# First operands of an attention block placed by selection matmuls, and the order of preparation and end rewritten

## Chip, cores and metric

The kernel runs on one core of a Trainium2 chip. The metric is the device time of one execution in microseconds (us), as the median of the runs. Engines are named as in the profile: PE (TensorE; PEld are its weight loads), DVE (VectorE), ACT (ScalarE), POOL (GpSimd) and SP (SyncE, which here issues nearly all DMAs).

## What is computed

One transformer layer over x of 2048 tokens by 128 features, 16 heads of 8, float32. Cut to what matters:

```python
h = layernorm(x) * (1 + ca) + sa
v = log_map(h)            # norms of h[1:], clip to +-8, sqrt, log; scales each token by a factor
q, k, vv = v @ Wq.T, v @ Wk.T, v @ Wv.T
g = metric(h)             # tanh(tanh((h - mu) @ W1.T + b1) @ W2.T + b2) * 0.1 + eta, by feature
sc = einsum('bhqd,bhkd->bhqk', q * g, k) / sqrt(8)
out = einsum('bhqk,bhkd->bhqd', softmax(sc), vv) @ Wo.T
x = x + ga * project(project(mu) + out * 0.1)
x = x + gb * (silu(h2 @ wg.T) * (h2 @ wu.T)) @ wd.T      # h2 = layernorm(x) * (1 + cb) + sb
```

## The kernel before, in words

Features lie on partitions, tokens along the free axis, in four blocks of 512 (`NB`, `BT`), each of four tiles of 128 tokens.

**Preparation.** After layer norm, PE transposes each block (`metric_T`), ACT copies it out (`copy_hT`), and DVE clips and squares it (`clip`, `square`). PE sums the squares of a tile by a one-column matmul (`norms`, L629). A chain of small DVE and ACT instructions (roots, a logarithm) makes the factor of each token (`fac`) and its time part (`dv0`). PE puts the latter into rows (`time_row`, L634) and spreads the factors over partitions (`factors`, L642), and DVE multiplies (L1056, `v_sb`). From there come keys (`k_of`, L648), queries (`q_of`, L669, multiplied by the metric `g_fm` of the block in `queries`, L1062) and values (`v_of`, L682, copied into `V_op` by `values`, L1109). The metric takes `metric1` (L600, two matmuls, tanh) and `metric2` (L613).

**Operands of the scores.** Keys and queries are split into three bf16 parts (`k_hi`, `k_mid`, `k_lo` and the same for q). The product of a head's scores needs its 8 features in 9 combinations of parts: 72 rows, and a 73rd (`SHIFT_ROW`) that takes an upper bound from the query's side and ones from the key's. So parts are stored to memory (`store_k`, L275; L300) and loaded back with a pattern that repeats them (`load_k`, L279; `load_q`, L286; `load_shift`, L295) into `K_op` and `Q_op`, where the key features of a head lie together. The bound needs the largest norm of a key over all blocks: squares (`k_square`), `nk`, `k_max` (L1079, L1084), `bound` (L501, ACT), `shift` (L1092). SP issues these DMAs in the order of its program. Of blocks 2 and 3 POOL stores the keys (L408). `Q_first` and `K_first[b]` are the semaphores of the loads for the first four heads (group 0), `Q_rest` and `K_loaded[g]` those of the other heads. 

**Blocks.** For each block of queries there are 64 steps (`STEPS`): 4 groups of heads by 16 key tiles. `score` (L756) makes two halves of two heads each into a ring of three PSUM slots; ACT takes the exponential of each half (L535); `product` (L773) multiplies the probabilities of the step two before by `V_op`, with a column of ones for the sum. In block 0 `later` puts the metric, queries and norms of blocks 1 to 3 between steps, in the steps that `M1_AT`, `M2_AT`, `Q_AT` and `NQ_AT` name; in blocks 1 to 3 the tail of the block before stands there (output projection, transposition, gate, up, down).

**End.** The last block's tail has nothing beside it: POOL makes two powers (L399), PE waits for the second (`epow_out`), issues warming matmuls (`keep_warm`, L689: 128x512 of ones, whose result nobody reads), transposes h2 (L788), ACT copies, and after gate, up and down DVE adds four tiles into `y` (L1320). SP stores `y` (L334), waits for its landing (L375) and for a flag, and branches on it: the second pass over the blocks (p = 1) is taken only if a sum of exponentials is out of range. It isn't with these inputs.

Warming matmuls also stand in the preparation: 3 after `norms`, 4 after `time_row`, 4 ahead of the first score.

## Time and profile before

| | |
|---|---|
| median of 3 runs | 585.8 us (585.29 to 588.24) |
| profiled execution | 587.03 us |
| its span | 585.2 us |
| preparation, to the first score | 57.8 us |
| four blocks, to the last exponential | 57.8 to 552.6 us |
| end | 552.6 to 585.2 us |
| mean granted clock of PE | 0.973 |

The time of an execution has a little beside the span (1.8 us in the profiled one). A granted clock (PEclk) of 1.00 is 2.4 GHz, 0.50 is 1.2 GHz. A float32 matmul has two records. Where starts overlap, a record's duration is longer than the distance to the next: the chain of waits gives the distances.

### The profile page before, as it was taken

The numbers are of one execution on the slowest core, as the hardware profiler recorded it, in microseconds if no ns is written. First come the engines' busy times: TensorE is split into PE (matmuls) and PEld (weight loads), VectorE is DVE, ScalarE is ACT, GpSimd is POOL, SyncE is SP. The second block draws the span as 40 slices with busy tenths as digits, with TensorE's granted clock in tenths as the row PEclk, the third lists the DMA queues.
The fourth block names the chain that finished last, engine by engine and source line by source line (L and its number), as shares of the span: only waits on it lengthen the run. The fifth ranks groups of instructions, "written<-read, shape, count | busy, mean of one in ns | idle before, by whom it ended". The sixth has DMA issues, their size and how long they took to land.

```text
span 585.2 us, 16099 instructions
## 1 busy us (share of the span) xinstructions
PE 550.1 (94%) x7318; PEld 251.7 (43%) x7318; DVE 154.7 (26%) x396; ACT 515.5 (88%) x583; POOL 17.8 (3%) x22
## 2 busy tenths in 40 slices
PE   2896999999999999999999999999999999999855
PEld 2553344554543333445543433455533334555322
DVE  6368005252460440010003500100006201000363
ACT  4444899999999999999999999999999999999711
POOL 2000000000000010000000100000001000000010
PEclk9978799999999999999999999999999999999978
DMA  6003672010310300000012100000100000001000
GB/s 192 4 1 124 183 201 74 1 33 7 110 30 1 91 5 10 2 10 2 3 46 52 43 10 2 10 2 3 46 10 4 8 4 4 8 2 51 17 0 24
DMA packets 13772, 20.92 MB, mean 36 GB/s; under 512 B 2043, under 2 KB 10363, under 8 KB 13411
## 3 DMA queue, kind: packets, MB, share of 16 engines
q1 hardware_dynamic: 12851, 17.48, 11.3%
q0 software_dynamic: 560, 1.97, 1.0%
q8 instruction: 59, 0.97, 0.7%
q10 hardware_dynamic: 288, 0.40, 0.2%
q14 instruction: 14, 0.11, 0.1%
HBM read 13.41 MB, written 4.19 MB: 30 GB/s over the span
## 4 chain that ended last, share of the span: by engine, by line
PE 80%; ACT 13%; DVE 3%; DMA 2%; SPq 1%; issue 1%; POOL 0%; DVEq 0%
PE ps L756 33%; PE ps L773 32%; ACT probs L535 12%; PE ps L682 8%; PE ps L689 1%; DMA probs<-x_dram 1%; PE ps L629 1%; PE ps L634 1%; PE ps L600 1%; PE ps L642 1%; DMA q_scr<-arena 1%; POOL small L399 0%; DMA Q_op<-wmod_sb 0%; ACT Q_op L436 0%; PE ps L613 0%
## 5 line engine op out<-in xcount | busy, mean ns | idle before, releaser
L535 ACT ACTIVATE probs<-ps 128x1024 f32<-128x1024 f32 x512 | 478.0, 1127 | 14.1 <-PE ps L756 12.5
L756 PE MATMUL ps<-Q_op,K_op 73*32 73x512 bf16 x4096 | 291.0, 382 | 1.3 <-DMA Q_op<-wmod_sb 1.0
L773 PE MATMUL ps<-probs,V_op 128*32 128x512 f32 x2048 | 273.0, 595 | 1.2 <-ACT probs L535 0.8
L756 PEld LDWEIGHTS ps<-Q_op,K_op 73*32 73x32 bf16 x4096 | 125.2, 96 | 220.6 <-issue 120.2
L773 PEld LDWEIGHTS ps<-probs,V_op 128*32 128x32 f32 x2048 | 71.8, 111 | 48.5 <-ACT probs L535 6.6
L1182 DVE COPY O_sb<-ps 128x512 f32<-128x512 f32 x16 | 11.1, 691 | 134.5 <-PE ps L773 134.5
L1305 DVE SCALAR_TENSOR_TENSOR arena<-arena,ps 128x512 f32<-128x512 f32 x12 | 8.3, 688 | 59.2 <-ACT arena L553 59.2
L1311 DVE TENSOR_TENSOR arena<-ps,arena 128x512 f32<-128x512 f32 x12 | 8.3, 692 | 55.5 <-PE ps L682 55.4
L1019 DVE TENSOR_SCALAR arena<-arena,cols 128x512 f32<-128x512 f32 x4 | 1.9, 486 | 59.6 <-ACT arena L448 59.6
L399 POOL TENSOR_TENSOR small<-small,half 128x4 f32<-128x4 f32 x4 | 5.5, 1384 | 392.4 <-DVE small L1275 392.4
L689 PE MATMUL ps<-ones_bf 128*128 128x512 bf16 x18 | 8.6, 625 | 8.8 <-POOL small L399 6.5
L1231 DVE RECIPROCAL arena<-arena 128x512 f32<-128x512 f32 (+1 forms) x4 | 13.4, 3352 | 0.1
L682 PE MATMUL ps<-wd_f,arena 128*32 128x128 f32 x384 | 13.2, 272 | 0.0
L682 PEld LDWEIGHTS ps<-wd_f,arena 128*32 128x32 f32 x384 | 11.6, 109 | 2.2 <-issue 0.6
L682 PE MATMUL ps<-arena,wg_f 128*32 128x512 f32 x96 | 12.6, 593 | 0.0
L682 PE MATMUL ps<-arena,wu_f 128*32 128x512 f32 x96 | 12.6, 592 | 0.0
L682 PE MATMUL ps<-Q_op,w_sb 128*32 128x512 f32 x96 | 12.6, 592 | 0.0
L547 ACT ACTIVATE arena<-ps,mod_cols 128x512 f32<-128x512 f32 x4 | 3.5, 871 | 10.1 <-PE ps L788 10.1
L1325 DVE TENSOR_TENSOR arena<-ps,arena 128x512 f32<-128x512 f32 x3 | 2.1, 692 | 35.2 <-PE ps L682 35.2
L553 ACT ACTIVATE arena<-ps 128x512 f32<-128x512 f32 x12 | 8.1, 678 | 3.4 <-PE ps L682 3.4
L452 ACT ACTIVATE small<-small 128x16 f32<-128x16 f32 x4 | 0.9, 216 | 10.6 <-DVE small L970 6.1
L1149 DVE RECIPROCAL O_sb<-arena 16x512 f32<-16x512 f32 x3 | 10.0, 3341 | 0.1
(178 smaller groups left out, 250.3 us busy)
## 6 DMA issues: line engine op xcount, KB each, us to landing
K_op<-k_scr SPq DMA_DIRECT2D x16, 288.0 KB
Q_op<-q_scr SPq DMA_DIRECT2D x9, 384.0 KB
arena<-O_sb SPq DMA_DIRECT2D x120, 16.0 KB
q_scr<-arena POOLq DMA_DIRECT2D x3, 384.0 KB, 3.0
probs<-x_dram SPq DMA_DIRECT2D x4, 256.0 KB, 5.0
x_res<-x_dram SPq DMA_DIRECT2D x4, 256.0 KB, 3.4
out_dram<-arena SPq DMA_DIRECT2D x4, 256.0 KB, 2.4
Q_op<-q_scr SPq DMA_DIRECT2D x3, 288.0 KB
```

The costliest lines, as they stand in the source:

```text
L535: act.activation(probs[:, 2 * ring(Bk, p, j) + half_, :], slot_bank(slot(Bk, p, u)), ACT.Exp)\
L553: act.activation(th[m], from_bank, ACT.Tanh, scale=0.5).then_inc(S["gate_th"], 1)
L600: pe.matmul(bank(4 + m), w1_sb[:, P * m:P * (m + 1)], hT[:, b, :], start=True, stop=True)\
L682: ins = pe.matmul(to[CW * c:CW * (c + 1), :], weights[:, CW * c:CW * (c + 1)], moving, start=start, stop=stop, tile_position=(0, CW * c))
L689: ins = pe.matmul(to, ones_bf[:, 0:P], ones_bf[:, 0:BT], start=True, stop=True)
L756: ins = pe.matmul(slot_bank(slot(Bk, p, u))[CW * c:CW * (c + 1), i, :], K_op[0:rows, kt // TPB, h, at_k:at_k + CW], Q_op[0:rows, at_q:at_q ...
L773: ins = pe.matmul(O_bank[32 * i:32 * (i + 1), :], V_op[:, kt, VW * h:VW * h + 32], probs[:, 2 * ring(Bk, p, j) + i // 2, BT * (i % 2):BT * ...
L1149: vec.did(dve.reciprocal(shift_f[b], root_b))
L1182: dve.tensor_copy(O_sb[:, g, :], O_bank).then_inc(S["o_evac"], 1)
L1231: c.did(dve.reciprocal(rec_T[rows, :], rec_T[rows, :]))
L1305: dve.scalar_tensor_tensor(gl[m], th[m], 1.0, gates, ALU.add, ALU.mult).then_inc(S["gated"], 1)
L1311: dve.tensor_tensor(hid[:, m, :], ups, gl[m], ALU.mult).then_inc(S["glu_done"], 1)
```

## The change

- **Selection.** POOL builds bf16 matrices of zeros and ones (`pick_k`, `pick_q`, `pick_s`) from the identity. For block 0 and each of the four heads of group 0, PE multiplies the three parts of k, accumulating, into the 72 rows of `K_op`, and those of q and the shift row into the 73 rows of `Q_op` (`make_k`, `make_q`, `make_shift`). ACT and DVE copy them from PSUM (`made_k`, `made_q`). The loads of these operands go away; the others keep going through memory, with the shift of the other 12 heads as a DMA of its own.
- **Order of the preparation.** All transpositions first, then `metric1`, norms, `metric2`; `tanh2` after the logarithm on ACT; `fac` doesn't wait for the row copies; the factor batches are mixed with key and query products. Squares of key blocks 2 and 3 move to DVE, behind copies by ACT (`k_copy`), and DVE makes the high parts of keys 1 to 3.
- **Values in block 0.** `v_of` of block b stands after the scores of step 0, 2, 4 or 6; `product` waits for the copied values. The ring of PSUM slots starts one further.
- **Warming matmuls.** 7 before the transpositions, 4 after `metric2`, 3 after `time_row`, none ahead of the first score; at the end 12 after the projection, 6 between the powers, 3 (were 5) after them.
- **End.** The last `y` is stored in two halves, and SP waits for them behind the flag's branch.

```diff
+V_AT = (0, 2, 4, 6)
 M1_AT, M2_AT, Q_AT, NQ_AT = ((7, 10), (21, 24), (35, 38)), (13, 27, 41), (16, 30, 44), (19, 33, 47)
...
+        pick = probs[:, 5, :].bitcast(BF16)
+        KC, QC = SHIFT_ROW, SHIFT_ROW + 2
+        pick_k = pick[:, 0:GH * PARTS * KC].rearrange("p (h a c) -> p h a c", h=GH, a=PARTS)
+        pick_q = pick[:, GH * PARTS * KC:GH * PARTS * (KC + QC)].rearrange("p (h a c) -> p h a c", h=GH, a=PARTS)
+        pick_s = pick[0:H, GH * PARTS * (KC + QC):GH * PARTS * (KC + QC) + GH * QC].rearrange("p (h c) -> p h c", h=GH)
+        K_MADE, Q_MADE = (5, 7, 2, 3), (0, 1, 5, 7)
...
-            return (u + 2 * STEPS * Bk) % 3 if p == 0 else u % 3
+            return (u + 1 + 2 * STEPS * Bk) % 3 if p == 0 else u % 3
...
-                if n == 0:
-                    sp.wait_ge(k_st[0], 16 * PARTS)
-                    load_k(0, 0, K_first[0])
-            sp.wait_ge(q_st[0], 16 * PARTS)
-            load_q(0, 0, Q_first, 0, GH)
-            sp.wait_ge(S["shift_ready"], 1)
-            load_shift(0, 0, Q_first, 0)
             store_k(1)
             sp.wait_ge(k_st[1], 16 * PARTS)
             load_k(0, 1, K_first[1])
             for b in range(2, NB):
                 sp.wait_ge(k_st[b], 16)
                 load_k(0, b, K_first[b])
+            sp.wait_ge(q_st[0], 16 * PARTS)
+            sp.wait_ge(S["shift_ready"], 1)
             load_q(0, 0, Q_rest, GH, H)
+            sp.dma_start(Q_op[SHIFT_ROW:SHIFT_ROW + 1, GH * BT:H * BT], shift_bf[0][GH:H, :]).then_inc(Q_rest, 16)
+            sp.wait_ge(k_st[0], 16 * PARTS)
             for g in range(1, NG):
...
-                store(NB * (p + 1) - 1)
-                sp.wait_ge(S["y_stored"], 16 * NB * (p + 1) + 1)
+                sp.wait_ge(S["y_half"], p + 1)
+                sp.dma_start(ot[:, NT - TPB:NT - 2, :], y[:, 0:2, :]).then_inc(S["y_stored"], 16)
+                sp.wait_ge(S["y_ready"], NB * (p + 1))
+                sp.dma_start(ot[:, NT - 2:NT, :], y[:, 2:TPB, :]).then_inc(S["last_stored"], 16)
...
+            sp.wait_ge(S["y_stored"], 16 * NB + 1)
+            sp.wait_ge(S["last_stored"], 16)
...
+            pool.memset(probs[:, 5, :], 0.0).then_inc(S["pick_zero"], 1)
+            pool.wait_ge(S["pick_zero"], 1)
+            by_head = ident_sb.rearrange("p (i h) -> p h i", h=H)[:, 0:GH, :]
+            for n in range(PARTS):
+                at_k = pick_k[:, :, n, PARTS * DH * n:PARTS * DH * (n + 1)].rearrange("p h (i s) -> p h i s", s=PARTS)
+                pool.tensor_copy(at_k, by_head.unsqueeze(3).to_broadcast([P, GH, DH, PARTS]))\
+                    .then_inc(S["pick_ready"], 1)
+                for a in range(PARTS):
+                    at_q = pick_q[:, :, n, PARTS * DH * a:PARTS * DH * (a + 1)].rearrange("p h (i s) -> p h i s", s=PARTS)
+                    pool.tensor_copy(at_q[:, :, :, n], by_head).then_inc(S["pick_ready"], 1)
+            pool.tensor_copy(pick_s[:, :, SHIFT_ROW], ident_sb[0:H, 0:GH]).then_inc(S["pick_ready"], 1)
...
-            copy_hT(0)
-            copy_hT(1)
+            for b in range(NB):
+                copy_hT(b)
             tanh1(0, 0)
-            copy_hT(2)
             tanh1(0, 1)
-            copy_hT(3)
-            act.wait_ge(S["clipped"], 1)
-            act.activation(squares[0], vT[:, 0, :], ACT.Square).then_inc(S["sq_act"], 1)
-            tanh2(0)
             act.activation(kmax[:, 6:7], half[:, 0:1], ACT.Sqrt)
...
-                act.activation(vT[0:1, b, :], bank(6)[32 * b:32 * b + 1, :], ACT.Identity).then_inc(S["rows_act"], 1)
+                act.activation(vT[0:1, b, :], bank(4)[32 * b:32 * b + 1, :], ACT.Identity).then_inc(S["rows_act"], 1)
+            tanh2(0)
             act.activation(kmax[:, 7:8], half[:, 0:1], ACT.Sqrt)
...
-            k_high(0)
+            act.activation(k_parts[0][:, 0, :], bank(0), ACT.Identity).then_inc(S["k_hi"], 1)
+            q_split1()
             k_square(1)
-            q_split1()
             act.wait_ge(S["k_res"], 1)
             act.activation(k_parts[0][:, 1, :], rks[0], ACT.Identity).then_inc(S["k_mid"], 1)
-            k_square(2)
+            k_copy(2)
             act.wait_ge(S["q_res"], 1)
             act.activation(q_parts[0][:, 1, :], rqs[0], ACT.Identity).then_inc(S["q_mid"], 1)
+            k_copy(3)
             act.activation(sqq[:, :], g_fm[:, 0, :], ACT.Square).then_inc(S["q_sq"], 1)
-            k_square(3)
-            k_high(1)
+            made_k(0)
+            made_k(1)
+            k_copy(1)
             bound()
             act.activation(silu_c[:, 1:2], c_c, ACT.Exp).then_inc(S["exp_table"], 1)
-            k_high(2)
-            k_high(3)
+            made_q(1)
+            made_k(3)
+            made_q(3)
...
+            def make_k(h):
+                to = bank(K_MADE[h])[0:SHIFT_ROW, :]
+                if h == 0:
+                    pe.wait_ge(S["pick_ready"], PARTS * (PARTS + 1) + 1)
+                elif h == 1:
+                    pe.wait_ge(S["q_f"], 1)
+                elif h == 2:
+                    pe.wait_ge(S["k_copied"], 1)
+                else:
+                    pe.wait_ge(S["k_copied"], 2)
+                for a, part in enumerate(("k_hi", "k_mid", "k_lo")):
+                    pe.wait_ge(S[part], 1)
+                    ins = pe.matmul(to, pick_k[:, h, a, :], k_parts[0][:, a, :], start=a == 0, stop=a == PARTS - 1)
+                ins.then_inc(S["kop_ps"], 1)
...
+            def make_q(h):
+                to = bank(Q_MADE[h])[0:SHIFT_ROW + 1, :]
+                if h == 0:
+                    pe.wait_ge(S["k_res"], 1)
+                    pe.wait_ge(S["k_sq"], 1)
+                elif h == 1:
+                    pe.wait_ge(S["k_copied"], 3)
+                else:
+                    pe.wait_ge(S["kop_act"], h - 1)
+                for n, part in enumerate(("q_hi", "q_mid", "q_lo")):
+                    pe.wait_ge(S[part], 1)
+                    pe.matmul(to, pick_q[:, h, n, 0:SHIFT_ROW + 1], q_parts[0][:, n, :], start=n == 0, stop=False)
+
+            def make_shift(h):
+                pe.wait_ge(S["shift_ready"], 1)
+                pe.matmul(bank(Q_MADE[h])[0:SHIFT_ROW + 1, :], pick_s[:, h, 0:SHIFT_ROW + 1], shift_bf[0],
+                          start=False, stop=True).then_inc(S["qop_ps"], 1)
+
             def v_of(b):
-                if b >= 2:
-                    pe.wait_ge(S["v_done"], b - 1)
-                elif b:
-                    pe.wait_ge(S["q_f"], 1)
+                pe.wait_ge(*((S["v_done"], b) if b else (S["qop_act"], 2)))
...
+            pe.wait_ge(S["ones_bf_ready"], 1)
+            keep_warm(7, bank(5))
+            for b in range(NB):
+                metric_T(b)
+            for m in range(MH):
+                metric1(0, m)
             for b in range(NB):
                 norms(b)
-            keep_warm(3, bank(5))
-            pe.wait_ge(S["m2_sb"], 1)
+            metric2(0)
+            keep_warm(4, bank(5))
             pe.wait_ge(S["dv_ready"], 1)
             for b in range(NB):
                 time_row(b)
-            keep_warm(4, bank(5))
+            keep_warm(3, bank(5))
             pe.wait_ge(S["hT_sb"], NB)
             pe.wait_ge(S["fac_ready"], 1)
-            for b in range(NB):
-                factors(b)
+            factors(0)
+            factors(1)
             k_of(0)
+            factors(2)
             q_of(0)
+            factors(3)
             k_of(1)
             pe.wait_ge(S["hs_ready"], 1)
             pe.wait_ge(S["zero_ready"], 1)
+            pe.wait_ge(S["rows_act"], 2)
             nk(0)
             k_of(2)
             k_of(3)
             nk(1)
+            make_k(0)
+            make_k(1)
             nk(2)
+            nk(3)
             nq(0)
-            nk(3)
-            for b in range(NB):
-                v_of(b)
+            make_q(0)
+            make_q(1)
+            make_k(2)
+            make_k(3)
+            make_shift(0)
+            make_shift(1)
+            make_q(2)
+            make_q(3)
+            make_shift(2)
+            make_shift(3)
...
+                if j in V_AT:
+                    v_of(V_AT.index(j))
...
+                if start and j == 0:
+                    if half_ == 0:
+                        pe.wait_ge(S["kop_act"], 3)
+                        pe.wait_ge(S["kop_dve"], 1)
+                    pe.wait_ge(S["qop_dve"], half_ + 1)
+                    pe.wait_ge(S["qop_act"], half_ + 1)
+                    if half_:
+                        pe.wait_ge(S["nk_done"], 1)
+                elif start and half_ == 0 and g == 0 and kt % TPB == 0:
                     pe.wait_ge(K_first[kt // TPB], 16)
-                    if kt == 0:
-                        pe.wait_ge(Q_first, 16 * QUERY_LOADS)
                 if start and half_ == 0 and g and kt == 0:
                     pe.wait_ge(K_loaded[g], 16 * NB)
-                    pe.wait_ge(Q_rest, 16 * PARTS)
+                    pe.wait_ge(Q_rest, 16 * (PARTS + 1))
...
+                if isinstance(Bk, int) and Bk == 0 and g == 0 and kt % TPB == 0:
+                    pe.wait_ge(S["v_done"], kt // TPB + 1)
...
+                keep_warm(12, bank(5))
+                pe.wait_ge(S["epow_out"], 2 * last + 1)
+                keep_warm(6, bank(5))
                 pe.wait_ge(S["epow_out"], 2 * (last + 1))
-                keep_warm(5, bank(5))
+                keep_warm(3, bank(5))
...
-            pe.wait_ge(S["q_f"], 1)
-            pe.wait_ge(S["v_done"], NB)
-            keep_warm(4, M_bank)
-            for done, n in (("v_sb", NB), ("k_sq", NB), ("k_hi", NB), ("k_res", NB), ("nk_done", 1), ("bound", 1)):
+            for done, n in (("v_sb", NB), ("bound", 1)):
                 pe.wait_ge(S[done], n)
...
-            clip(1)
-            square(1)
-            clip(2)
-            square(2)
-            clip(3)
-            square(3)
+            for b in range(NB):
+                clip(b)
+                square(b)
...
-            for b in range(2):
-                dve.wait_ge(S["rows_ps"], b + 1)
-                vec.did(dve.tensor_copy(vT[0:1, b, :], bank(6)[32 * b:32 * b + 1, :]))
             vec.after()
             dve.wait_ge(S["ln_out"], 1)
             dve.scalar_tensor_tensor(fac, ln_u, 0.001, fac, ALU.max, ALU.mult).then_inc(S["fac_ready"], 1)
             for b in range(NB):
+                if b < 2:
+                    dve.wait_ge(S["rows_ps"], b + 1)
+                    vec.did(dve.tensor_copy(vT[0:1, b, :], bank(4)[32 * b:32 * b + 1, :]))
+                    vec.after()
+                else:
+                    dve.wait_ge(S["rows_act"], b - 1)
+                if b == 2:
+                    metric(0)
                 dve.wait_ge(S["fac_ps"], b + 1)
-                if b >= 2:
-                    dve.wait_ge(S["rows_act"], b - 1)
                 dve.tensor_tensor(vT[:, b, :], vT[:, b, :], bank(b), ALU.mult).then_inc(S["v_sb"], 1)
...
@@ -1158,21 +1260,29 @@
             k_rest(0)
             queries_rest(0)
             k_low(0)
+            k_square(2)
             queries_low(0)
+            k_square(3)
             k_max()
+            shift(0)
+            made_q(0)
+            made_k(2)
+            made_q(2)
+            k_high(1)
+            k_rest(1)
+            k_middle(1)
+            k_low(1)
             dve.wait_ge(S["ones_ready"], 1)
             values(0)
-            shift(0)
             values(1)
-            k_rest(1)
-            k_middle(1)
-            values(2)
-            k_low(1)
-            values(3)
+            k_high(2)
             k_rest(2)
-            k_rest(3)
             k_middle(2)
             k_low(2)
+            values(2)
+            values(3)
+            k_high(3)
+            k_rest(3)
             k_middle(3)
             k_low(3)
...
                                                     ALU.add)
-                            if t < TPB - 1:
+                            if t == 1:
+                                ins.then_inc(S["y_half"], 1)
+                            elif t < TPB - 1:
                                 c.did(ins)
```

Two places where the order moves. PE in the preparation, before (L594 transpositions, L600 and L613 the metric, L629 norms, L689 warming, L634 time rows):

```order
L594 MATMUL ps<-fixed_sb,arena 128x128 x4
L600 MATMUL ps<-Q_op,w_sb 128x512 x2
L594 MATMUL ps<-fixed_sb,arena 128x128 x12
L613 MATMUL ps<-Q_op,w_sb 128x512 x2
L629 MATMUL ps<-mod_cols,arena 128x1 x16
L689 MATMUL ps<-ones_bf 128x512 x3
L634 MATMUL ps<-fixed_sb,small 1x128 x16
```

and after (L741 warming, L624 transpositions, L630 and L643 the metric, L653 norms, L658 time rows):

```order
L741 MATMUL ps<-ones_bf 128x512 x7
L624 MATMUL ps<-fixed_sb,arena 128x128 x16
L630 MATMUL ps<-Q_op,w_sb 128x512 x2
L653 MATMUL ps<-mod_cols,arena 128x1 x16
L643 MATMUL ps<-Q_op,w_sb 128x512 x2
L741 MATMUL ps<-ones_bf 128x512 x4
L658 MATMUL ps<-fixed_sb,small 1x128 x16
```

The norms stand ahead of the second metric product. SP behind the start's loads, before:

```order
L275 DMA k_scr<-arena 128x512 x3
L300 DMA q_scr<-arena 128x512
L279 DMA K_op<-k_scr 72x1x2048
L300 DMA q_scr<-arena 128x512 x2
L286 DMA Q_op<-q_scr 24x1x2048 x3
L295 DMA Q_op<-wmod_sb 1x16x512
L275 DMA k_scr<-arena 128x512 x3
L279 DMA K_op<-k_scr 72x1x2048 x3
L286 DMA Q_op<-q_scr 24x1x6144 x3
L279 DMA K_op<-k_scr 72x1x2048 x12
```

and after:

```order
L283 DMA k_scr<-arena 128x512 x3
L308 DMA q_scr<-arena 128x512 x3
L283 DMA k_scr<-arena 128x512 x3
L287 DMA K_op<-k_scr 72x1x2048 x3
L294 DMA Q_op<-q_scr 24x1x6144 x3
L318 DMA Q_op<-wmod_sb 1x12x512
L287 DMA K_op<-k_scr 72x1x2048 x12
```

One K load, three Q loads and the old shift load are gone; the loads for the other heads still stand behind the three of key blocks 1 to 3, each of which waits for its store.

## Rows read from the trace of the kernel before

**Rows 1.** The page, part 1: busy us, share of the span, instructions.
```profile
PE 550.1 (94%) x7318; PEld 251.7 (43%) x7318; DVE 154.7 (26%) x396; ACT 515.5 (88%) x583; POOL 17.8 (3%) x22
```

**Rows 2.** The chain of waits from 13 to 62 us: start us, us, what.
```profile
13.81 1.10 PE ps L594 x4
...
15.77 3.78 PE ps L600 x4
...
23.09 1.98 PE ps L613 x4
25.08 4.38 PE ps L629 x32
...
31.70 4.30 PE ps L634 x29
...
37.81 3.57 PE ps L642 x32
...
46.47 1.72 DMA k_scr<-arena
...
49.64 3.55 DMA q_scr<-arena
...
57.82 4.46 PE ps L756 x40
```

**Rows 3.** The timeline, 29 to 50 us: start us, us, engine line op out<-in xcount [idle before <-releaser].
```profile
29.48 0.17 DVE L1012 TENSOR_SCALAR small<-ps 128x16 f32<-128x16 f32 x1 [4.58 <-PE ps L629]
...
33.91 0.25 DVE L1045 RECIPROCAL small<-small 128x16 f32<-128x16 f32 x1
...
43.21 0.69 DVE L1062 TENSOR_TENSOR arena<-ps,arena 128x512 f32<-128x512 f32 x1 [1.10 <-PE ps L669]
...
47.70 2.13 PE L682 MATMUL ps<-w_att_sb,arena 128*32 128x128 f32 x64
48.12 0.69 DVE L1079 TENSOR_REDUCE kmax<-ps 128x1 f32<-128x512 f32 x1 [0.76 <-PE ps L662]
...
49.61 0.68 ACT L501 ACTIVATE O_sb<-ps,kmax 16x512 f32<-16x512 f32 x1 [1.49 <-DVE kmax L1084]
```

**Rows 4.** Stretches: us, busy (x instructions), PEclk, DMA share, GB/s; the first of L629 alone.
```profile
24.90:27.50 2.60, 2.58 (x24) 2.58 (x23) 0.99 0.00 0
...
27.50:37.60 10.10, 9.15 (x49) 5.45 (x49) 5.49 (x25) 4.28 (x8) 0.00 (x0) 0.50 0.01 2
...
54.60:64.90 10.30, 8.95 (x64) 3.03 (x68) 3.43 (x7) 4.71 (x6) 1.69 (x2) 0.51 0.62 204
```

**Rows 5.** Timeline of the DMA issues of POOL and SP, and two stretches, as before.
```profile
57.62 1.69 POOL L408 DMA_DIRECT2D k_scr<-arena  x2 [47.69 <-DVE arena L1103]
...
60.81 0.77 SPq L279 DMA_DIRECT2D K_op<-k_scr  x1
...
64.07 0.75 SPq L279 DMA_DIRECT2D K_op<-k_scr  x1
...
64.86:78.60 13.74, 13.74 (x189) 5.63 (x184) 0.00 (x0) 13.50 (x15) 0.00 (x0) 1.00 0.65 170
...
48.21:52.30 4.09, 3.41 (x117) 2.88 (x110) 3.93 (x16) 2.66 (x5) 0.00 (x0) 1.00 0.44 140
```

**Rows 6.** The chain of waits in the first block and at the last block's end.
```profile
67.13 0.86 PE ps L773 x6
...
85.69 1.72 PE ps L682 x14
...
538.78 13.86 ACT probs L535 x15
```

**Rows 7.** The timeline near 566 us, and the landing of the last store.
```profile
566.08 1.11 DVE L1295 TENSOR_SCALAR arena<-arena,mv,small 128x128 f32<-128x128 f32 x4 [1.13 <-POOL small L399]
...
566.10 2.31 PE L689 MATMUL ps<-ones_bf 128*128 128x512 bf16 x5 [6.54 <-POOL small L399]
...
out_dram<-arena SPq DMA_DIRECT2D x1, 256.0 KB, 2.3
```

71 lines of the change are left out of this document (44 added, 27 removed).

## Prediction, made before the changed kernel ran

> **What bounds the kernel now.** The busy shares come first: TensorE works 94% of the span and ScalarE 88% [rows 1], so the 64 steps of a block can hardly be shortened by an edit that adds no engine. The chain of waits then says where the span isn't a block: from 0 to 57.8 us it is preparation, 57.8 to 553 the blocks, and the last 32 us the end. In the preparation the chain [rows 2] passes through the transposition of block 0, its two metric products (3.78 us, though four records of the same form take 1.98 later, at L613), the norms (to 29.5), the time rows, the factors (from 37.8), the first keys and queries, and then DMA pieces: the keys' store (1.72 us), the queries' store (3.55 us) and the loads of the first operands, until the first score at 57.8. From the last cast of k to the first score TensorE does only work that has to be done somewhere (values) or nothing. So the preparation is bound by single waits, the first 47 steps of block 0 by TensorE (a product 0.86 us, two halves of scores 0.86 us, the later metric work between them) and plain steps by ScalarE, at 13.86 us for 15 exponentials, 0.92 each [rows 6]. Last I read the granted clock: it stood at the lower level, 1.2 GHz, from 27.5 to 37.6 and again from 54.6 to 64.9 us [rows 4]. It fell the first time after one-column matmuls and the second time after TensorE had stood idle.
>
> **The change, part by part, in the time of the profiled execution.**
>
> *Transpositions first, norms before the second metric product.* TensorE starts its transpositions at 13.8 as before. Seven warming matmuls ahead of them fill a gap that was idle (10.6 to 13.8), at most 3.0 us at the lower level's 0.43 us each: they cost nothing, and are there to remove the doubled price of the metric products. With 16 transpositions in a row the last copy hT ends near 17.2, and four pairs of clip and square at 1.24 us follow each other from 15.3, to 20.2 (0.43 and 0.69 us in the rows, with 0.12 between). The two metric products take 1.7 us from 16.2, then the 32 norm records at 0.11 us (24 of them ran in 2.6 us before the clock fell [rows 4]) take 3.5: norms done at **21.4 against 29.48** [rows 2, 3], 8.1 us earlier. If the first metric products still cost 3.78 us, it is 23.5.
>
> *From the norms to the first queries.* The roots and logarithm keep their chain: fac is ready 4.7 us after the norms (29.48 to 34.2 in the rows [rows 3]), now 26.1, and doesn't wait for row copies any more. TensorE has metric product 2 (1.7), four warming matmuls (0.9) and then the time rows, from 24.0. I price these at the 4.30 us that they took at 1.2 GHz, so 28.3; at the higher level they could be 3.2. Three warming matmuls (0.65), two factor batches at 0.89 (3.57 for four), the first key product 0.86, a third batch, the query product, the fourth, and the second key product (31.6, 32.5, 33.4, 34.3, 35.1). Two table loads, for tanh and for the root, now stand on ScalarE between Ln and the key squares, beside the factors; they end near 32. DVE's last v product ends at 35.0, the queries are multiplied at **35.8 against 43.9** [rows 3].
>
> *Selection instead of memory.* Removed for group 0 of block 0: one K load, three Q loads, one shift load, behind the two stores of the chain. Added: 12 selection matmuls for keys, 12 for queries, 4 for shifts. The nearest rows price one at 0.215 us (16 scores in four column groups, 0.86) to 0.43 (at the lower clock); I take 0.215, so 6.0 us in all, most of it in waits for k_lo (38.4) and the norms' maximum. Eight evacuations of 72 or 73 rows: the rows have 0.69 us for DVE and 0.68 for ScalarE from PSUM at 512 columns, whatever the rows of the tile [rows 3]; I take these, shared between the two engines. Behind them the chain is: maximum of the key norms, started when the fourth norm product is there, at 40.8 (DVE squares of two blocks 1.4 us stand ahead), 1.4 us for it as before (48.12 to 49.5), the bound 0.7 and the shift 0.45 to 43.4, the shift matmuls, queries 2 and 3 made to 45.6, their shifts 46.0, their evacuations 46.7. First half of step 0 at **46.1 against 57.8**, 11.7 us earlier, second half at 46.8. The pool engine's 14 small casts and one memset are done by 16 us at its row-like 0.2 to 0.9 us, 20 us ahead of their reader; if they were late every us would show at once.
>
> *Values in block 0.* Four batches, 64 records in 2.13 us for two [rows 3], are 0.9 us each between the first steps: 3.6 us on TensorE where it is the bound. So this part is no gain, it only is not ahead of step 0. It has a second price: the later blocks' keys still go through memory, and now DVE splits them behind values. Step 16 comes, at full clock, after 32 halves (13.8), 14 products (12.1), values 3.6, metric work 3.4 (1.72 for a pair [rows 6]), 0.7 for the late second half and first exponentials, and 1.0 for key block 1: its low part is ready at 49.0, stored by 50.8 (1.72), landed 4.0 later at 54.8 (the first K load was issued at 48.21 and its bytes flowed until 52.3 [rows 5]), while step 4 asks at 53.8. That makes 34.6, thus 80.7. Key block 3 waits for the last values (62.7), four DVE instructions (2.2), and the pool queue's store: 57.62 to 60.81 was 3.2 us for the first of them, 5.6 for the second, which shared the queues [rows 5]. I take 3.2, as nothing is beside it now: load issued at 68.2, the rest of the queries at 69.0, plus 0.6 for the separate shift row. What stands behind, 2.36 MB with group 1's keys, took 13.7 us at 170 GB/s [rows 5]. Group 1 is there at 83.3: **step 16 waits 2.6 us** and starts at 83.3 against 90.66. Of 11.7 us won, 7.3 remain. From there block 0 and the others are instruction by instruction as before.
>
> A rule of the Trainium skill speaks to this term: DMA: Bandwidth & Descriptors, Specifications, gives about 358 GB/s per core between memory and chip. By it the 2.36 MB are an estimated 6.6 us, group 1 is there at 76 and step 16 doesn't wait; the sum would be 572.9 or so. The trace's 170 GB/s with the DMA engines 65% busy speaks against it.
>
> *The end.* The five warming matmuls ran from 566.10 at the lower level's 0.43 us, and so held the last transposition until 568.2, a microsecond after its data (DVE's h2 at 567.2) [rows 7]. With 12 and 6 matmuls in the idle time and three ahead, transposition starts at 567.2, at the higher level takes 0.43 instead of 0.85, and ScalarE's copy starts at 567.9, where it was 569.3: **1.4 us**, or 0.8 if the clock still falls. The 12 end at 562.2, before their next wait ends (563.0), so they hold nothing. The last store (issued 579.09, landed 2.3 later [rows 7]) is in two halves, and SP no longer waits for it before the flag branch. 3.8 us lie between landing and the span's end; the branch is in them. Bounds 0 and 2.3 (all of the landing hidden); I take **1.5**. For the halves' size alone I count nothing.
>
> The same page (section Anatomy of one DMA) has a fixed part of about 2 us and bytes over 436 GB/s. That is an estimate of 0.3 us for half of 256 KB less, and no more.
>
> **Sum.** 7.3 + 1.4 + 1.5 = 10.2 us. The profiled execution took 587.0 (span 585.2), so it would be 576.8; the median of the runs shown is 1.2 lower, 585.8, and becomes **575.6**. Half a per cent, what a measurement of this kernel can tell from no change, is 2.9 us.
>
> **Rivals.**
> - *Group 1 is in time* (pool's store as quick as 3.2 and the load faster than 170 GB/s without the old loads beside it). No wait at step 16: 2.6 less, 573.0; with the time rows at the higher clock 571.9. For it: its rate is a mean over a start beside the old third load. Against: the load of key block 3 stands ahead now too. 0.22.
> - *The end gives nothing*: the landing path is needed anyway and the clock falls between the warming groups. 575.6 + 2.9 = 578.5. For it: the branch could be fetched only at the end. 0.12.
> - *The lower clock covers one more stretch*, in factors and key products or over the first steps, as in rows 4: 10 us at half rate cost up to 5.1 us. 580.7. For it: one-column and one-row matmuls remain, and the four warming ones before the loop are gone. Against: by my times TensorE has no idle gap over 2 us after 36. 0.15.
> - *Change that isn't one*: pool's store takes 5.6 us or the maximum chain is longer, and one of the last two as well; -2.4 and -5.1 leave 2.7 or less of gain: 583 to 588. 0.05.
> - *Slower*: the lower clock stays on through block 0. A us of it costs 0.5. The gain is used up after 20 us, a loss of 0.5% needs 26; at 36 us it is 575.6 + 18 = 593.6. For it: in the old start even scores one after the other took from 57.8 to 64.9 to get the clock back. Against: no stretch longer than 10.3 us. 0.04.
>
> **Numbers.** My forecast (step 16 waits 1 to 5 us) has 0.42. Its own bounds are 573.5 and 578.5 (the pool store at 5.6 makes it 578.0). With the rival above and those at 578.5 and 580.7 inside, the range is 571.0 to 581.5. Faster by over 0.5% (below 582.9): 0.42 + 0.22 + 0.12 + 0.15 = 0.91; same 0.05; slower 0.04.
>
> **What would show it.** Norms read by DVE near 21.4; time rows over by 28.3 or sooner; first queries near 35.8; first score near 46 and its second half 0.7 later; no DMA into K_op or Q_op before the second key block's; four value batches in steps 0 to 6; a wait of TensorE for K_op loads at step 16 of 2 to 3 us, with its start near 83.3; ScalarE's last h2 copy 1.4 us nearer to the last exponential; 1.5 us less between last store and span's end. The prediction is wrong if the first score is later than 50, if step 16 doesn't wait or waits over 5 us, or if the clock is low in steps 0 to 16.

## The result, and the profile after

| | before | changed |
|---|---|---|
| median of 20 runs each | 585.79 us (584.54 to 588.24) | 583.67 us (581.25 to 588.10) |
| profiled execution, its span | 587.03, 585.2 us | 583.64, 581.8 us |
| mean granted clock of PE | 0.973 | 0.985 |

The ratio is 0.9956 (95% interval 0.9940 to 0.9971): 0.44% faster, 2.6 us, which by the bound of the prediction (0.5%) is no change. Forecast were 575.6 us and a range of 571.0 to 581.5. The two profiled executions, beside each other:

| | before | predicted | changed |
|---|---|---|---|
| norms read by DVE | 29.48 | 21.4 | 21.69 |
| queries multiplied, end | 43.90 | 35.8 | 35.98 |
| first score | 57.82 | 46.1 | 45.88 |
| step 16 starts | 90.66 | 83.3 | 86.82 |
| group 0's sums copied (L1182, now L1292) | 94.98 | 7.3 earlier | 94.20 |
| last sums copied | 553.82 | 7.3 earlier | 552.97 |
| last sums to the copy of h2 | 15.48 | 14.1 | 14.13 |
| y to the span's end | 7.02 | 5.5 | 5.83 |

So the preparation came out within 0.3 us, and of the 11.9 us won at the first score 0.8 are left when group 0's sums are copied. From there nothing changes up to the last sums. The end gives 1.35 and 1.2 us. 0.8, 1.35 and 1.2 are the 3.4 us between the spans.

Lines of DVE's and PE's timeline answer to [rows 3] (start us, us, then as there): the norms are read at 21.69, the queries multiplied by 35.98, and the halves of the first score start at 45.88 and 46.67.

```profile
21.69 0.17 DVE L1089 TENSOR_SCALAR small<-ps 128x16 f32<-128x16 f32 x1 [1.62 <-PE ps L653]
...
35.30 0.68 DVE L1142 TENSOR_TENSOR arena<-ps,arena 128x512 f32<-128x512 f32 x1
...
45.88 0.62 PE L835 MATMUL ps<-Q_op,K_op 73*32 73x512 bf16 x8
46.67 0.61 PE L835 MATMUL ps<-Q_op,K_op 73*32 73x512 bf16 x8 [0.18 <-DVE Q_op L1186]
```

The loss stands in PE's timeline at step 16 of the changed kernel. Before, scores (L756) and products (L773) followed each other there without a gap. Step 16 is the second half of the record at 90.23, as eight score matmuls take 0.43 us:

```profile
89.37 1.06 PE L773 MATMUL ps<-probs,V_op 128*32 128x512 f32 x8
90.23 1.06 PE L756 MATMUL ps<-Q_op,K_op 73*32 73x512 bf16 x16
91.10 1.06 PE L773 MATMUL ps<-probs,V_op 128*32 128x512 f32 x8
...
94.98 0.68 DVE L1182 COPY O_sb<-ps 128x512 f32<-128x512 f32 x1
```

In the changed kernel:

```profile
79.67 1.04 PE L854 MATMUL ps<-probs,V_op 128*32 128x512 f32 x8
80.53 0.61 PE L835 MATMUL ps<-Q_op,K_op 73*32 73x512 bf16 x8
86.82 1.04 PE L835 MATMUL ps<-Q_op,K_op 73*32 73x512 bf16 x8 [5.68 <-DMA K_op<-k_scr]
87.64 1.92 PE L854 MATMUL ps<-probs,V_op 128*32 128x512 f32 x8
...
94.20 0.69 DVE L1292 COPY O_sb<-ps 128x512 f32<-128x512 f32 x1 [0.43 <-PE ps L854]
```

PE is idle for 5.68 us, and behind the gap a product takes 1.92 us and not 1.04. The granted clock says why, as in [rows 4] (us, PE busy, PEclk, DMA share, GB/s). The first of two stretches is the second metric product, right behind the 32 norm records; the second begins inside the idle gap.

```profile
21.90:25.10 3.20, 3.19 (x4) 0.50 0.02 5
83.50:93.80 10.30, 6.98 (x48) 0.52 0.78 196
```

From step 16's start to the copy of group 0's sums are 7.38 us where before there were 4.32: the lower clock costs 3.06 behind the wait.

What releases step 16 is read from the chain of waits (start us, us, what), the counterpart of [rows 5]:

```profile
61.80 0.68 DVE V_op L1211 x3
62.48 0.34 DVE arena L1195
...
64.03 0.70 DVE arena L1205
64.74 0.30 issue
65.04 2.96 DMA k_scr<-arena
...
68.02 0.75 SPq L287
...
68.89 0.65 SPq L294
...
74.77 12.00 DMA K_op<-k_scr
86.77 0.04 issue
86.82 1.04 PE ps L835 x7
```

The last values, key block 3's split behind them, its store by the pool engine (2.96 us), SP's requests for key block 3 (68.02) and the rest of the queries (68.89): each is within 0.3 us of its forecast. The landing is not. From 68.89 to 86.77 are 17.9 us, where 13.7 and 0.6 were taken. The mean rate in this time was the 170 GB/s of [rows 5], the bytes were more than the 2.36 MB of the prediction:

```profile
DMA packets 715, 3.04 MB, mean 170 GB/s; under 512 B 114, under 2 KB 126, under 8 KB 641
```

At the end the counterpart of [rows 7]: the last transposition is no longer held and runs at the higher clock, and the last store is two DMAs.

```profile
566.40 0.66 PE L869 MATMUL ps<-fixed_sb,arena 128*128 128x128 f32 x4 [0.33 <-DVE arena L1405]
...
567.10 0.78 ACT L577 ACTIVATE arena<-ps,mod_cols 128x512 f32<-128x512 f32 x1 [8.72 <-PE ps L869]
...
576.49 0.39 SPq L374 DMA_DIRECT2D out_dram<-arena  x1
576.92 0.47 SPq L376 DMA_DIRECT2D out_dram<-arena  x1
```

### The profile page after: what moved, and what is told of

The parts are those of the page before. It is cut to its first block, busy times and chain, and to the rows that moved or that the text cites. A ratio compares the mean times of both kernels' runs of the same rounds, so it can differ in the third digit from the quotient of the medians.

```text
span 581.8 us, 16228 instructions
## 1 busy us (share of the span) xinstructions
PE 554.8 (95%) x7363; PEld 248.9 (43%) x7365; DVE 160.4 (28%) x405; ACT 518.8 (89%) x586; POOL 21.3 (4%) x36
## 4 chain that ended last, share of the span: by engine, by line
PE 76%; ACT 13%; DMA 4%; DVE 4%; SPq 1%; issue 1%; POOL 0%; DVEq 0%
PE ps L835 32%; PE ps L854 31%; ACT probs L565 12%; PE ps L734 8%; DMA K_op<-k_scr 3%; DMA k_scr<-arena 1%; DMA probs<-x_dram 1%; SPq L287 1%; PE ps L666 1%; PE ps L653 1%; PE ps L643 1%; PE ps L700 0%; ACT arena L577 0%; PE ps L624 0%; DVE stat L1037 0%
## 5 line engine op out<-in xcount | busy, mean ns | idle before, releaser
L835 PEld LDWEIGHTS ps<-Q_op,K_op 73*32 73x32 bf16 x4096 | 122.3, 96 | 227.8 <-issue 120.6
L1292 DVE COPY O_sb<-ps 128x512 f32<-128x512 f32 x16 | 11.1, 691 | 134.6 <-PE ps L854 134.6
L741 PE MATMUL ps<-ones_bf 128*128 128x512 bf16 x35 | 10.2, 431 | 2.7 <-POOL small L410 2.4
L1339 DVE TENSOR_SCALAR arena<-arena 128x512 f32<-128x512 f32 (+1 forms) x4 | 1.7, 426 | 29.6 <-DMA arena<-O_sb 29.6
```

What stands on the lines that cost most here:

```text
L741: ins = pe.matmul(to, ones_bf[:, 0:P], ones_bf[:, 0:BT], start=True, stop=True)
L835: ins = pe.matmul(slot_bank(slot(Bk, p, u))[CW * c:CW * (c + 1), i, :], K_op[0:rows, kt // TPB, h, at_k:at_k + CW], Q_op[0:rows, at_q:at_q ...
L1292: dve.tensor_copy(O_sb[:, g, :], O_bank).then_inc(S["o_evac"], 1)
```

## Experiments

Theory W, formed from this profile: what is missing was lost at step 16, to the late load and to the clock that fell in the idle. All kernels are the changed one with one edit, unless said otherwise. A ratio is that to the kernel before, measured beside the run, so ratios compare better than medians. "Sums" is the start of group 0's copy in the profiled execution (94.20 in the changed kernel).

| run | median us | ratio, 95% | longest wait of PE for K_op | sums |
|---|---|---|---|---|
| e1_early | 582.97 | 0.9944 (0.9925 to 0.9964) | 5.1, step 8 | 93.30 |
| e2_warm | 581.95 | 0.9922 (0.9891 to 0.9952) | 0.5, 5.3 filled | 91.80 |
| e3_hold | 582.62 | 0.9935 (0.9906 to 0.9964) | 4.0, step 16 | 93.86 |
| e5_spread | 576.80 | 0.9849 (0.9816 to 0.9881) | 1.1, step 12 | 85.74 |
| e9_keys3 | 576.15 | 0.9827 (0.9804 to 0.9851) | 1.1, step 4 | 85.29 |
| e6_norms | 583.23 | 0.9948 (0.9925 to 0.9972) | 7.5, step 16 | 95.43 |
| e8_both | 574.79 | 0.9819 (0.9785 to 0.9853) | 1.4, step 12 | 84.09 |
| e10_keys3n | 574.07 | 0.9799 (0.9778 to 0.9819) | 1.4, step 4 | 84.86 |
| e13_q12 | 583.13 | 0.9934 (0.9899 to 0.9969) | 3.4, step 16 | 91.44 |
| e14_k8 | 585.00 | 0.9979 (0.9954 to 1.0004) | 5.7, step 16 | 92.66 |

**All of it in front (e1_early).**

```diff
             load_k(0, 1, K_first[1])
...
+            load_q(0, 0, Q_rest, GH, H)
+            sp.dma_start(Q_op[SHIFT_ROW:SHIFT_ROW + 1, GH * BT:H * BT], shift_bf[0][GH:H, :]).then_inc(Q_rest, 16)
...
+            load_k(1, 0, K_loaded[1])
+            load_k(1, 1, K_loaded[1])
             for b in range(2, NB):
...
                 load_k(0, b, K_first[b])
+                load_k(1, b, K_loaded[1])
...
```

The loads shown are gone from their old place behind key block 3's.

> The changed kernel with one edit: the queries' remaining heads, their shift row and group 1's keys of blocks 0 and 1 are asked for right behind the first load of key block 1, when SP's queue has nothing to do, and group 1's keys of block 2 and 3 right behind group 0's of the same block. Theory W (all that was won and is missing was lost at step 16, as its operands landed 5.7 us late and the idle TensorE then ran 10.3 us at 1.2 GHz, 5.1 us): behind the last store only 3 loads of 288 KB are left, 0.88 MB or 5.2 us at the 170 GB/s of the changed kernel's trace, so group 1 lands near 75, step 16 starts near 81 without a wait, the granted clock stays high, and the time is 583.7 - 5.7 - 5.1 = 573 (571.5 to 575). Rival C (the clock falls there by itself, wait or not): no wait, but 1.2 GHz between 83 and 94; 578. Rival D (block 0 is held by something else behind step 16, as DVE's metric chain): no wait, high clock, but the group's sums are evacuated less than 3 us earlier; 580 to 583.

Step 16 no longer waits, but the time hardly moves: the 573 of theory W failed here. The chain of waits shows a wait that had not been priced:

```profile
55.79 0.70 DVE arena L1208
56.49 0.29 issue
56.79 8.99 DMA k_scr<-arena
65.79 4.53 DMA K_op<-k_scr
70.32 0.04 issue
70.36 1.04 PE ps L838 x8
```

The store of key block 2 took 9.0 us behind 1440 KB of loads, step 8 waited 5.1 us for it and for the load behind it, and the score behind the gap (L838, 1.04 us for x8) runs at 1.2 GHz: the same loss at another step.

**The wait filled (e2_warm).** `keep_warm(24, ...)` ahead of step 16's wait, into the bank of its scores.

> The changed kernel with 24 warming matmuls (512 columns each, into the bank that the next scores write) between TensorE's last work before step 16 and its wait for group 1. 24 by 0.215 us are 5.2 us of the 5.7 idle. Theory W: step 16 still starts near 86.8, but with the granted clock high, so that the 10.3 us at half rate (5.1 us) are not paid: 578.5 (577 to 580). Rival C (the clock falls there by itself): still 1.2 GHz for some 10 us, 583.7. Rival E (the clock costs nothing, as ScalarE's exponentials at 0.92 us a pair of scores are the bound of those steps): the clock is high but the time is 582.5 to 583.7.

Stretches from the filled wait on, as above (us, PE busy, PEclk, DMA share, GB/s):

```profile
80.00:85.00 5.00, 5.00 (x49) 1.00 0.80 196
85.00:90.00 5.00, 5.00 (x44) 1.00 0.78 197
90.00:95.00 5.00, 4.78 (x68) 1.00 0.76 193
```

The clock is 1.00 up to the sums. From step 16's start (87.55) to the sums are 4.25 us, against 7.38: 3.1 us are the clock's, not 5.1. Of the 10.3 us at half rate that the expectation counted in full, the first 3.3 lie in the idle gap, and the 6.6 us of work from 86.82 to 93.4, where the changed kernel's clock rose again, can lose half at most. The ratio falls by 0.0034, 2.0 us, with intervals that overlap, and the median stays above theory W's 577 to 580. So it is the trace, not the time, that speaks against rivals C and E: the clock does not fall by itself, and it does cost.

**Nothing behind (e3_hold).** `sp.wait_ge(K_loaded[1], 16 * NB)` ahead of groups 2 and 3.

> The changed kernel, but SP asks for the keys of groups 2 and 3 only once group 1's have landed. It tells apart why group 1 took 17.9 us from the first request for queries to landing, where 13.7 were predicted. In the changed kernel 3.04 MB flowed in that time at 170 GB/s, where group 1 and the queries are 2.36 MB from the last key block on. Theory O (group 2's and 3's pieces overtake it, as 16 DMA engines do not keep step): with nothing behind, only 2.0 to 2.36 MB flow, 12 to 14 us, and group 1 lands at 81 to 83.5; step 16 waits 0 to 2.5 us, the clock may stay high: 575 to 579. Theory R (the rate of these loads itself is the limit, 139 GB/s in the first ten us, whoever stands behind): lands at 85.5 to 87, step 16 waits as long, clock low: 583 to 584.

Group 1 landed at 86.74, 16.3 us after the first request for queries (70.47). In programs with the changed kernel's loads this time was 17.9 us (its own), 18.1 (e7_oldend), 19.4 (e6_norms) and at most 17.5 (e2_warm, where the wait is filled). The bytes of that time:

```profile
DMA packets 542, 2.40 MB, mean 148 GB/s; under 512 B 96, under 2 KB 108, under 8 KB 468
```

So both theories hold in part. 0.64 MB of groups 2 and 3 do overtake (3.04 against 2.40 MB), but they take little from group 1: alone it gets 148 GB/s, not 170. The 1.6 us between 17.9 and 16.3 come from one execution each, and the programs with unchanged loads differ by as much.

**The loads spread (e5_spread).**

```diff
             load_k(0, 1, K_first[1])
...
+            load_q_part(0)
             for b in range(2, NB):
...
                 load_k(0, b, K_first[b])
+                if b == 2:
...
+                    load_q_part(1)
+                    load_q_part(2)
```

> The changed kernel with the load of the queries' other 12 heads split over the gaps of block 0's key chain: one part (288 KB) behind the load of key block 1, two parts and the shift row behind that of key block 2, so that 576 KB less than in the run with all of it in front stand ahead of key block 2's store, and behind key block 3's own load only group 1's keys are left, 1.18 MB. Theory W (step 16 late by 5.7 us of loads, and the clock's fall behind it): the 2.4 MB that took 16.3 us in the run that held groups 2 and 3 (148 GB/s) become 1.47 MB, 10 us from key block 3's load at 69.2, so group 1 lands near 80 and step 16 starts near 81 without a wait; key block 3's store may be 1 us later, so up to 1.5 us of wait at step 12. No lower clock in block 0: 583.7 - 5.7 - 5.1 = 573 (571.5 to 576 with the wait at step 12). Rival Q (these transfers only move the wait, as with all in front, where key block 2's store took 9.0 us and step 8 waited 5.1): 3 to 6 us of wait at step 12, clock falls, 582 to 584.

576.8 us, 0.8 above theory W's range, which had priced the clock at 5.1 us and not at 3.06. Its mechanism holds: step 16 does not wait, step 12 waits 1.1 us, and the clock does not fall in block 0. Against e1_early the loads are the same and stand otherwise between the stores: 288 KB and not 1440 KB are asked for between the load of key block 1 and the store of key block 2.

**Key block 3 ahead of values (e9_keys3).**

```diff
             k_low(2)
-            values(2)
-            values(3)
             k_high(3)
             k_rest(3)
             k_middle(3)
             k_low(3)
+            values(2)
+            values(3)
```

> The changed kernel, but on DVE the four instructions that split key block 3 stand ahead of the values of blocks 2 and 3 and not behind them; SP's queue is the changed kernel's. Theory V (the loads are late because the change put the values into block 0 and key block 3's split behind them: DVE idles 2 and 3.5 us for TensorE's values there while the split stands in its queue): the split ends 7 us earlier, near 57, the pool engine's second store goes out right behind its first and lands near 61, key block 3 and the rest of the queries are asked for at 61 to 63 and group 1, 16 to 18 us later, has landed by 80. Step 16 starts at 81 or below without a wait, step 12 does not wait either (0.45 us), the clock stays high: 583.7 - 5.7 - 0.4 - 3.1 (the part of the lower clock that was paid up to the sums of group 0) - 0 to 2 = 573 to 574.5, ratio 0.981 to 0.985. Rival Q (the pool's second store now shares the queues with the first, as the two took 5.6 us in the kernel before, and with key block 2's load): step 8 or 12 waits 2 to 4 us instead, 577 to 580. Rival R (values late by 0.3 us hold TensorE's values batches and the metric products behind them): 1 to 2 us, 575 to 576.

SP's queue is untouched here. DVE's timeline (above the changed kernel, below this one) shows what the edit does: the split (the first of its four instructions, L1195) starts at 55.32 and not at 62.40, where it stood behind values for which DVE itself had been waiting 3.44 us.

```profile
61.60 0.89 DVE L1211 COPY V_op<-ps 128x128 f32<-128x128 f32 x4 [3.44 <-PE ps L734]
62.40 0.42 DVE L1195 CAST arena<-arena 128x512 bf16<-128x512 f32 x1
```

```profile
55.32 0.42 DVE L1195 CAST arena<-arena 128x512 bf16<-128x512 f32 x1
...
57.90 0.88 DVE L1211 COPY V_op<-ps 128x128 f32<-128x128 f32 x4 [0.24 <-PE ps L734]
```

The rest of the queries is then asked for at 61.81 (was 68.89), step 16 starts at 80.95 without a wait and the sums are copied at 85.29, 8.9 us earlier. That is, within 0.2 us, the wait of 5.68, the clock's 3.06 and step 12's 0.45, less 0.43 that step 4 waits longer. The second pool store right behind the first cost nothing (rival Q), nor did values 0.6 us later (rival R). The ratio is inside theory V's, 1.7% below the kernel before, the median 1.6 us above its range. In the profiled execution the clock also fell once more at the end (0.83 from 560 to 565 us), which put y 1.26 us later.

**Warming between norms (e6_norms, e8_both, e10_keys3n).** One warming matmul behind each norm batch, in place of the four behind the second metric product: in the changed kernel, with the spread loads, and with key block 3 first.

> The changed kernel, but the four warming matmuls behind the second metric product stand one by one behind each of the four norm batches. It tests what let the clock fall at 21.9 us in the changed kernel (and earlier in the runs since), and what that costs. Theory N (32 norm records of one column in a row let the clock fall): it stays high until step 16, the second metric product takes 1.7 instead of 3.4 us and the first score comes 1 to 2 us earlier, but the same comes earlier in the key chain too, so the whole gains 1 to 2 us: 582.3 in the changed kernel's terms, ratio to before 0.993 to 0.994. [...]

> The spread loads and the warming matmuls between the norm batches together. If both theories hold, TensorE's clock is high from start to end: 573 - 1.5 = 571.5 (570 to 575), ratio 0.976. If the loads only move the wait: 581 to 583. If the clock falls at the norms anyway: as with the spread loads alone.

> Key block 3's split ahead of the values of blocks 2 and 3, and the warming matmuls between the norm batches. If theory V holds and the clock stays high at the norms, as it did with the spread loads (first keys 1.8 us earlier, granted clock 1.00 from 15 to 570 us): 571.5 to 573, ratio 0.978 to 0.981, and no wait of over 0.6 us in block 0. If the clock falls at the norms all the same, as in the run with the warming alone, where it was 0.80 and 0.86 there: 573 to 575.

In e8_both's profiled execution the clock was 1.00 from 15 us to the last products; in the other two it was 0.80 and 0.86, 0.73 and 0.93 between 20 and 30 us. So the warming helps in some executions, not in all, and e6_norms (the interval holds the changed kernel's 0.9956) shows nothing. e10_keys3n is the fastest kernel of the study, 574.07 us, 2.0% below the kernel before, and its 0.003 to the same without warming is inside the intervals.

**The end alone.** In the changed kernel with the old end (e7_oldend), and in the kernel before with the new end (e4_end), its warming matmuls (e11_warmend) or its store (e12_storeend) alone.

> The changed kernel with the end of the kernel before: five warming matmuls ahead of the last transposition, the last store in one piece, the flag branch behind its landing. Theory: 1.36 us of clock at the transposition and 0.3 to 1.2 of the store are lost again: 585.4 to 586.2 in the changed kernel's terms, a ratio of 0.9985 to 1.000 to the kernel before, so that the front alone gains nothing that can be measured. Rival (in the kernel before with the new end, the execution's time grew 2.2 us around its span, so the end gives nothing): the same as the changed kernel, ratio 0.9956.

> The kernel before with the change's end alone: 12, 6 and 3 warming matmuls before the last transposition, the last store in two halves, and the branch on the flag not behind its landing. Theory: 1.35 us from the transposition at the higher clock and 1.2 from the store, as the two traces show: 2.6 less, 583.2, a ratio of 0.9956. Then what the whole change gained (2.6) is its end, and its front gained 0.8 at most. Rival: the parts at the end need the earlier start of block 0 in some way (x rows or the clock's state), and the end gives under 1 us here: 585.

> The kernel before with the 12, 6 and 3 warming matmuls ahead of the last transposition, and its old store. Theory: y is written 1.36 us nearer to the last sums, the span and the time are 1.4 us shorter, ratio 0.9975, and the execution's time is 1.8 us over its span as in the kernel before. Rival: the 2.2 us that stood around the span in the kernel before with the whole new end come with the warming matmuls (a longer program): the time is 4.0 us over the span, ratio 1.001.

> The kernel before with its last store in two halves and the flag branch not behind its landing, and the five old warming matmuls. Theory: 0.4 to 1.2 us less between y and the span's end, 1.8 us around the span, ratio 0.998 to 0.9995. Rival: the 2.2 us that stood around the span in the kernel before with the whole new end belong to the store that nobody waits for before the branch: 4.0 us over the span, ratio 1.002.

| run | median us | ratio, 95% | time beside the span, profiled |
|---|---|---|---|
| e7_oldend | 587.00 | 1.0005 (0.9979 to 1.0031) | 1.8 |
| e4_end | 585.91 | 0.9995 (0.9979 to 1.0012) | 4.0 |
| e11_warmend | 585.41 | 0.9983 (0.9963 to 1.0003) | 2.9 |
| e12_storeend | 584.88 | 0.9984 (0.9970 to 0.9999) | 1.8 |

Without its end the changed kernel is no faster than the one before: behind the new front, the end is worth the 2.6 us measured, as its trace says. It is not worth them everywhere. In the kernel before the two halves give 1 us each by their ratios, at the edge of what the intervals tell, and together nothing that can be measured: y comes 1.36 us earlier there too (23.0 us behind the last sums), but in all executions 3.7 to 4.0 us instead of 1.8 then lie beside the span. The new store alone leaves them at 1.8, the warming matmuls alone bring them to 2.2 to 3.2. Why, and why the changed kernel with the same end stays at 1.8, is open.

**How many engines carry a load (e13_q12, e14_k8).** The queries' copy in memory laid out so that a part's load reads 24 rows in one dimension, not 8 by 3; and the other way round, group 1's key loads in three pieces of 8 by 3.

```diff
-q_scr = nc.dram_tensor("q_scr", (NB, PARTS, D, BT), BF16, kind="Internal").ap()
+q_scr = nc.dram_tensor("q_scr", (NB, DH, PARTS, H, BT), BF16, kind="Internal").ap()
...
-src = q_scr[b, :, :, :].rearrange("s (i h) t -> i s (h t)", i=DH)[:, :, first * BT:last * BT]
+src = q_scr[b, :, :, :, :].rearrange("i s h t -> (i s) (h t)")[:, first * BT:last * BT]
```

> The changed kernel with the queries' memory copy laid out by index, part and head, so that a part's load reads 24 rows in one dimension and not 8 by 3; the stores of the queries become eight pieces each. Theory K (a load is dealt to the largest number of engines up to 16 that divides its outermost dimension on both sides: 8 of 16 for a queries' part, which fits the DMA share of 0.50 to 0.54 there, 12 for a keys' load, which fits 0.77): the queries' three parts flow on 12 engines. 864 KB at about 139 GB/s were 6.4 us, at about 200 they are 4.4; group 1 lands 2 us earlier, near 84.8, the share in the first us of these loads is 0.7 to 0.8, step 16 waits 3.7 instead of 5.7 us; 581 to 582 if the clock still falls. Rival D (the rate is set by what memory or the pieces' size gives, or by issue): lands at 86.8 as before, 583.7. The rule is from the Trainium skill, DMA: Bandwidth & Descriptors, How many engines (k).

> The changed kernel with each of group 1's four key loads as three loads of 24 rows, whose source is 8 by 3, as a queries' part has it; the bytes and the pieces are the same. Theory K (engines by the outermost dimension): these loads now run on 8 engines and not on 12, 139 and not 200 GB/s: 1.18 MB take 8.5 instead of 5.9 us, group 1 lands 2 to 3 us later, at 89 to 90, with a DMA share near 0.5 until then; step 16 waits 8 to 9 us, 586 to 587. Rival D: the same bytes in the same pieces land at the same time, at most 0.5 us later by the eight more requests of SP: 583.7 to 584.5.

Stretches of 71 to 75 us (DMA share and GB/s last) of the changed kernel, e13_q12 and e14_k8, in this order:

```profile
71.00:75.00 4.00, 1.00 0.61 154
```

```profile
71.00:75.00 4.00, 1.00 0.75 182
```

```profile
71.00:75.00 4.00, 1.00 0.54 150
```

The shares follow the shape of the load as theory K has it. With the queries on more engines group 1 landed 16.2 us after the first request, 1.7 us sooner than in the changed kernel (in the runs with unchanged loads it was 17.5 to 19.4), and step 16 waited 3.4 us. But with its keys on fewer engines it took 17.6 us, no more than before (the median is 1.3 us higher, with intervals that overlap): between 75 and 79 us a share of 0.48, 8 of 16 engines, moved 158 GB/s, where 0.68, 11 of 16, moved 141 in the changed kernel (below, the changed kernel ahead of e14_k8).

```profile
75.00:79.00 4.00, 1.00 0.68 141
```

```profile
75.00:79.00 4.00, 1.00 0.48 158
```

Theory K gives the share and perhaps part of the queries' time. It does not explain why these loads run near 150 GB/s until 79 us, and the same kind of load at 196 from 83.5 on. That stays open.

## Why the prediction was wrong

- **Preparation: right, with luck in one place.** Norms, queries, first score and its second half (46.67) came within 0.3 us. But two terms were mis-sized and cancelled: the second metric product took 3.44 us, not 1.7, as the clock fell to 1.2 GHz near 21.7, right behind the norms; the time rows ran at the higher level (2.3, not 4.30) and paid it back.
- **Selection: right.** Nothing of K_op or Q_op was loaded before key block 1, and key block 1's wait at step 4 was 0.66 us (1.0 predicted). That selection, order and values each gave their part is read from the trace; no run takes one of them out alone.
- **Step 16 ready at 80.7: right**, 80.96 (80.53 and 0.43 for the scores that start there). Step 12's wait of 0.45 us was not foreseen.
- **The term that failed: 13.7 + 0.6 us for group 1's load.** It was 17.9. It rested on the 2.34 MB that flowed from 64.86 to 78.60 in the kernel before [rows 5]. That row counts whatever bytes moved, and names no landing: nobody waited for group 1 there, since step 16 came at 90.66. In the changed kernel 3.04 MB moved until group 1 was complete, and with nothing behind it 2.40 MB still took 16.3 us, 148 GB/s. So of the 3.6 us too few about 2 are the rate, whose cause stays open, and at most 1.6 the overtaking bytes. The wait became 5.7 us, not 2.6.
- **"From there block 0 and the others are instruction by instruction as before": wrong, a term put at nothing.** An idle gap had already been seen to end in the lower clock [rows 4], but the argument asked only about gaps up to step 16, and not what its own forecast wait would do: it said "no idle gap over 2 us after 36" and had a wait of 2.6 in its sum. With 5.7 us of idle the clock cost 3.06. The rival of one more stretch at 1.2 GHz (0.15, 580.7) had the mechanism and the wrong place, and no late load beside it. In e5_spread and e8_both the clock stayed at 1.00 behind waits of 1.1 and 1.4 us; in e13_q12 it was down to 0.50 about 2 us after a wait of 3.4 had ended. What a wait of 2.6 would have done no run shows.
- Of the 6.5 us missing at group 0's sums (7.3 predicted, 0.8 measured), 3.1 are the longer wait, 3.06 the clock and 0.45 step 12. e5_spread and e9_keys3, which take the wait away, get 8.5 and 8.9 us back at the sums.
- **The end: right in the changed kernel**, 1.35 and 1.2 us for 1.4 and 1.5. The run with the old end gives them back; in the kernel before, the same end gave nothing that can be measured. The section of the Trainium skill, DMA: Bandwidth & Descriptors, Anatomy of one DMA, that stands beside this term is about DMAs issued from GpSimd, and SP issues this store; the sum did not use its figure.
- **The rival on group 1 in time** stood beside the figure of the Trainium skill, DMA: Bandwidth & Descriptors, Specifications, of about 358 GB/s; over its whole load group 1 got 148 GB/s with nothing behind it. By the Trainium skill, same page, How many engines (k), a DMA runs on the largest number of engines, up to 16, that divides the outermost dimension of both its sides. For a part of the queries, 8 by 3 into 24 rows, that is 8 of 16; the DMA share of 0.54 from 69 to 72 us in the changed kernel, while these parts and key block 3 flow, agrees with it.
- **Values in block 0** were priced as 3.6 us on PE and as a place ahead of key block 3's split on DVE. The second was the larger one: 7 us of the load's start, which e9_keys3 takes back without giving up the values' place on PE.
- The prediction named a wait of over 5 us at step 16, and a low clock in steps 0 to 16, as what would make it wrong. Both came.

## What to carry to other kernels

A start that comes earlier moves the deadline of every load behind it: for each, take request and landing from a wait that ended on it, not from a rate over a stretch, which counts bytes of others, and order the in-order engine that feeds the store by deadline and not by where its data come from. Then ask of each wait that remains whether TensorE idles in it, and price the lower clock behind it, as a second cost. A transfer moved into a quiet stretch still stands ahead of the next store: e1_early lost at step 8 what it won at step 16.

## What the hardware showed unexpectedly

- The lower clock's stretches differ between executions of one kernel: the changed one ran between 581.25 us at a mean granted clock of 0.991 and 588.10 at 0.981.
- During 32 one-column matmuls of 0.11 us back to back, or within 2 us behind them, the clock fell in all 13 profiled executions that have them in a row (at 27.5 us in the kernel before, near 21.7 in the changed kernel), although PE was busy during them.
- A higher DMA share did not mean more bytes: 158 GB/s at a share of 0.48 (e14_k8) and 141 at 0.68 (changed kernel), both from 75 to 79 us, and 196 at 0.78 from 83.5 us on.
- Time beside the span was 1.8 or 1.9 us in the kernel before and the changed one, 2.2 to 3.2 and 3.7 to 4.0 in two that differ from the kernel before at the end alone.
